# Weight pieces moved behind the next chunk's input split, with the first tiles and the tail reordered

## The edit

Of the pieces of chunks 3 to 6, nine are taken from between gates and `hg` and stand in a new list, `LATE`, behind the split of the next chunk's x (VectorE) and behind the copies of this chunk's output (ScalarE). The language ids are loaded from GpSimd's queue and not from ScalarE's. ScalarE does one SiLU of a single column before layer 1. In slots 0 and 1 some operations of ScalarE and VectorE change places, and TensorE does two of the four steps of one base product (six matmuls) ahead of the rank parts. In the tail the second half of the last tile's down product is done before the middle part of the first half.

```diff
@@ -44,7 +44,9 @@
 NP = len(PIECES)
 NSTAGE = 4
 
-BEHIND = (1, 3, 0, 3, 4, 4, 4, 0)
+BEHIND = (1, 3, 0, 2, 2, 1, 1, 0)
+
+LATE = (0, 0, 0, 1, 2, 3, 3, 0)
 STORES = {"bdn": 2, "bgu": 1}
 
 
@@ -99,6 +101,7 @@
         batch_sb = sb("batch_sb", [1, BATCH], I32)
         t_own = sb("t_own", [P, NA, 2, R1])
         td_own = sb("td_own", [P, NA, R1])
+        one_silu = sb("one_silu", [P, 1])
 
 
         splitting = ExitStack()
@@ -240,13 +243,18 @@
         z_last_landed = [sem(f"z_last_landed{fb}") for fb in range(NB)]
         last_turned = sem("last_turned")
         last_hi_done, last_lo_done, last_landed = sem("last_hi_done"), sem("last_lo_done"), sem("last_landed")
-        last_bd_landed, last_added, last_stored = sem("last_bd_landed"), sem("last_added"), sem("last_stored")
+        last_bd_landed, last_added = sem("last_bd_landed"), sem("last_added")
+        last_stored = sem("last_stored")
 
         block = ctx.enter_context(nc.Block())
 
         def pieces_of(c):
-            first = sum(BEHIND[:c])
+            first = sum(BEHIND[:c]) + sum(LATE[:c])
             return range(first, first + BEHIND[c])
+
+        def late_pieces_of(c):
+            first = pieces_of(c).stop
+            return range(first, first + LATE[c])
 
         def a_parts():
 
@@ -340,7 +348,7 @@
                     sp.wait_ge(x_lo_done, KD * (c + 2))
                     load_wd(2 * (c - NCH + 4))
                     load_wd(2 * (c - NCH + 4) + 1)
-                for n in pieces_of(c + 1):
+                for n in (*late_pieces_of(c), *pieces_of(c + 1)):
                     store_piece(n)
             sp.wait_ge(named_landed, 16)
             for s in range(2):
@@ -399,6 +407,9 @@
                                     pattern=[[-1, P]], channel_multiplier=1).then_inc(consts_done, 1)
             nc.gpsimd.affine_select(out=lower[:], in_=lower[:], compare_op=ALU.is_gt, fill=0.0, base=0,
                                     pattern=[[1, E0], [-1, E0]], channel_multiplier=0).then_inc(consts_done, 1)
+            for j in range(P // SEQ):
+                pool.dma_start(lang_sb[SEQ * j:SEQ * (j + 1), :],
+                               lang[j:j + 1].to_broadcast([SEQ, NCH * SUB])).then_inc(lang_landed, 16)
             nc.gpsimd.memset(earlier[:], 1.0).then_inc(consts_step, 1)
             nc.gpsimd.memset(upto[:], 1.0).then_inc(consts_step, 1)
             nc.gpsimd.iota(ids_col0[:], [[0, 1]], base=0, channel_multiplier=1).then_inc(plan_consts, 1)
@@ -486,9 +497,6 @@
             def load_x(c):
                 act.dma_start(x_in[c % 2][:], x_v[:, :, c * N:(c + 1) * N]).then_inc(x_landed[c % 2], 16)
 
-            for j in range(P // SEQ):
-                act.dma_start(lang_sb[SEQ * j:SEQ * (j + 1), :],
-                              lang[j:j + 1].to_broadcast([SEQ, NCH * SUB])).then_inc(lang_landed, 16)
             for k in range(KD):
                 act.wait_ge(x_first_landed[k], 16)
                 nc.scalar.copy(x_hi[:, k], x_in[0][:, k]).then_inc(x_hi_done, 1)
@@ -582,9 +590,14 @@
                 for m in range(KD):
                     act.wait_ge(l0_summed, KD * c + m + 1)
                     nc.scalar.copy(y_out[:, :, m], acc[:, m].rearrange("p (b t) -> p b t", b=PCH)).then_inc(x1_ready, 1)
+                for n in late_pieces_of(c):
+                    split_hi(n)
                 if c + 3 < NCH:
                     act.wait_ge(x_lo_done, KD * (c + 2))
                     load_x(c + 3)
+
+            nc.scalar.activation(one_silu[:], ident[:, 0:1], ACT.Silu)
+
             def silu(i, s, fb):
 
                 n, par = NB * i + fb, (s + fb) % 2
@@ -652,8 +665,8 @@
                 if at == 0:
                     for q in WD_ORDER[:4]:
                         split_wd_hi(q)
+                    silu(0, s, 0)
                     a_hi(1)
-                    silu(0, s, 0)
                     split_wd_hi(0)
                     silu(0, s, 1)
                     split_wd_hi(1)
@@ -970,6 +983,8 @@
                     for k in range(KD):
                         dve.wait_ge(x_hi_done, KD * c + KD + k + 1)
                         lo(x_lo[:, k], x_in[(c + 1) % 2][:, k], x_hi[:, k], x_lo_done)
+                for n in late_pieces_of(c):
+                    split_lo(n)
             dve.wait_ge(own_done, 2)
 
             def own_t(i, s):
@@ -1078,15 +1093,15 @@
 
             def slot(i, s, at):
                 if at == 0:
-                    split_wd_lo(2)
                     own_t(0, s)
                     turn_t(0)
+                    split_wd_lo(2)
                     split_wd_lo(3)
                     split_wd_lo(4)
                     split_wd_lo(5)
                     dve.wait_ge(y_zeroed, 1)
+                    hidden(0, s, 0, at)
                     a_lo(1)
-                    hidden(0, s, 0, at)
                     split_wd_lo(0)
                     hidden(0, s, 1, at)
                     split_wd_lo(1)
@@ -1198,13 +1213,13 @@
 
             pe.wait_ge(split_lo_done, NP)
 
-            def base(i, s, fb, g):
+            def base(i, s, fb, g, k0=0, k1=KD):
 
                 at = AW + 2 * FO[fb] + g * FN[fb]
                 first = 0 if fb == 0 and g == 0 else at
                 cols = slice(first, at + FN[fb])
                 bank = (gate_ps, up_ps)[g][(s + fb) % 2][:, 0:at + FN[fb] - first]
-                for k in range(KD):
+                for k in range(k0, k1):
                     mm = product(bank, (xs[s][0][:, k], xs[s][1][:, k]), (wg_hi[:, k, cols], wg_lo[:, k, cols]), k == 0, False)
                 return mm
 
@@ -1245,7 +1260,7 @@
             def last_down(f0, f1, h):
 
 
-                pe.wait_ge(last_lo_done, 1 if f0 == FT[0][0] else 2 if f0 == FT[2][0] else 3)
+                pe.wait_ge(last_lo_done, 1 if f0 < FT[1][0] else 2 if f0 >= FT[2][0] else 3)
                 for f in range(f0, f1):
                     for part, w in ((last_hi, 2 * f), (last_hi, 2 * f + 1), (last_lo, 2 * f)):
                         mm = nc.tensor.matmul(last_ps[h], part[:, f], wd[:, w, h * DH:(h + 1) * DH],
@@ -1275,6 +1290,12 @@
                     base(i, s, 0, 1)
                     after(pe, silu_done, NB * i)
                     base(i, s, 1, 0)
+                    if at < 2:
+
+                        if at == 0:
+                            pe.wait_ge(x1_ready, KD * NCH)
+                        after(pe, h1_done, NB * i)
+                        base(i, s, 1, 1, 0, 2)
                     pe.wait_ge(t_turned, i + 1)
                     rank_part(i, s, 0, 0, gate_summed)
                     rank_part(i, s, 0, 1, up_summed)
@@ -1282,7 +1303,7 @@
                         pe.wait_ge(x1_ready, KD * NCH)
                     rank_part(i, s, 1, 0, gate_summed)
                     after(pe, h1_done, NB * i)
-                    base(i, s, 1, 1)
+                    base(i, s, 1, 1, 2 if at < 2 else 0)
                     rank_part(i, s, 1, 1, up_summed)
                     if at >= 2:
                         low_rank_out(i - 2, down_ps, bd_sb, bd_landed, 64 * (i - 2) + 64)
@@ -1300,15 +1321,17 @@
                     last_down(0, FT[0][1], 0)
                     last_down(FT[2][0], NF, 0)
                     turn_last_td(i - 2)
-                    last_down(FT[1][0], FT[1][1], 0)
+
                     pe.wait_ge(adn_lo_done, NT)
                     last_down(0, FT[0][1], 1)
-                    low_rank_out(NT - 2, down_ps, bd_sb, bd_landed, 64 * (NT - 1))
                     pe.wait_ge(adn_lo_done, NT + 1)
                     last_down(FT[2][0], NF, 1)
                     last_down(FT[1][0], FT[1][1], 1).then_inc(down_summed, 1)
+                    low_rank_out(NT - 2, down_ps, bd_sb, bd_landed, 64 * (NT - 1))
+                    last_down(FT[1][0], FT[1][1] - 1, 0)
                 if at == NT + 1:
                     turn_last_td(i - 2)
+                    last_down(FT[1][1] - 1, FT[1][1], 0)
                     low_rank_out(NT - 1, last_ps, last_bd, last_bd_landed, 64)
 
             slots(pe, slot)
```

## What the kernel has to compute

```python
# layer 0: base matrix and 8 experts of rank 16, the best two per token
logits = x @ Wr.T + 5 * one_hot(language)
gates  = softmax over the two largest logits
x = x + x @ W.T + 2 * sum_e gates[e] * (x @ A[e].T) @ B[e].T
# layer 1: gated MLP, F = 1376, each matrix with a rank-16 adapter chosen per sequence
gate = x @ W_gate.T + 0.5 * (x @ A_gate[a].T) @ B_gate[a].T
up   = x @ W_up.T   + 0.5 * (x @ A_up[a].T) @ B_up[a].T
act  = silu(gate) * up
x = x + act @ W_down.T + 0.5 * (act @ A_down[a].T) @ B_down[a].T
```

## Baseline

| | |
|---|---|
| median of 3 runs | 976.84 us (975.72 to 977.81) |
| the profiled execution, time and span | 974.43 us, 972.6 us |
| TensorE busy | 960.0 us (99%) |
| VectorE, ScalarE, GpSimd busy | 661.2, 209.1, 233.2 us |
| granted TensorE clock, mean | 0.999 of full speed |
| TensorE busy in 80 to 100, 100 to 120, 160 to 172 us | 19.52, 19.23, 11.19 us |
| VectorE's gates of chunk 4 ready; TensorE turns them | 91.05 us; 96.22 us |

### One profiled run, no edit

How to read it: one execution, slowest core, us unless ns; L and a number is a source line. 1 busy time by engine, 2 the same in 40 slices (tenths; PEclk the granted TensorE clock), 3 DMA queues, 4 the chain that set the end, 5 groups by cost and what they waited for, 6 DMA issues and landing times.

```text
span 972.6 us, 19243 instructions
## 1 busy us (share of the span) xinstructions
PE 960.0 (99%) x5358; PEld 861.6 (89%) x5358; DVE 661.2 (68%) x2072; ACT 209.1 (21%) x349; POOL 233.2 (24%) x449
## 2 busy tenths in 40 slices
PE   8999999999999999999999999999999999999997
PEld 6888788899999999999999999999999999999997
DVE  6877765877766666666666666667666666667662
ACT  4424443411111111111111111111111111111110
POOL 2001100122222222132222222222222222222112
PEclk9999999999999999999999999999999999999999
DMA  8747777656566655566666566565555655556543
GB/s 284 245 166 179 223 307 237 203 172 184 175 179 183 182 176 174 177 187 181 184 184 184 173 184 183 177 177 178 174 178 179 178 173 172 171 173 181 171 136 85
DMA packets 95267, 180.14 MB, mean 185 GB/s; under 512 B 22723, under 2 KB 56260, under 8 KB 93956
## 3 DMA queue, kind: packets, MB, share of 16 engines
q1 hardware_dynamic: 49008, 84.41, 28.7%
q10 hardware_dynamic: 29284, 53.07, 17.6%
q0 software_dynamic: 16944, 42.30, 14.8%
HBM read 125.03 MB, written 54.66 MB: 185 GB/s over the span
## 4 chain that ended last, share of the span: by engine, by line
PE 91%; DVE 3%; DMA 3%; issue 1%; ACT 1%; SPq 0%; DVEq 0%; ACTq 0%
PE acc L1233 26%; PE rot L1139 9%; PE rot L1140 9%; PE rot L1141 9%; PE acc L1139 6%; PE acc L1140 6%; PE acc L1141 6%; PE aux L1139 4%; PE aux L1140 4%; PE aux L1141 4%; PE rot L1217 2%; DMA stage<-wgu 2%; PE aux L1217 1%; PE acc L1217 1%; DMA x_scratch<-y_out 0%
## 5 line engine op out<-in xcount | busy, mean ns | idle before, releaser
L1233 PE MATMUL acc<-wd,z_hi 128*128 128x272 f32 x1364 | 226.7, 288 | 0.0
L1233 PEld LDWEIGHTS acc<-wd,z_hi 128*128 128x128 f32 x1364 | 195.4, 189 | 0.7
L1139 PE MATMUL rot<-wg,xs_hi 128*128 128x480 f32 (+3 forms) x384 | 144.1, 375 | 0.4 <-ACT s_sb L594 0.4
L1140 PE MATMUL rot<-wg,xs_hi 128*128 128x480 f32 (+3 forms) x384 | 144.0, 375 | 0.0
L1141 PE MATMUL rot<-wg,xs_lo 128*128 128x480 f32 (+3 forms) x384 | 143.5, 374 | 0.0
L1233 PE MATMUL acc<-wd,z_lo 128*128 128x272 f32 x682 | 140.8, 288 | 0.0
L997 DVE STREAM_TRANSPOSE t_blocks<-t_rep 32x64 f32<-32x64 f32 x512 | 120.9, 236 | 7.7
L1233 PEld LDWEIGHTS acc<-wd,z_lo 128*128 128x128 f32 x682 | 106.2, 188 | 0.0
L475 POOL DMA_DIRECT2D out<-res x124 | 62.2, 502 | 181.9 <-DVE res L1057 164.3
L443 POOL DMA_DIRECT2D xt_in<-x_scratch x128 | 69.0, 539 | 148.4 <-issue 148.4
L1008 DVE STREAM_TRANSPOSE t_blocks<-td_rep 32x32 f32<-32x32 f32 x480 | 97.4, 203 | 7.2
(11 more groups left out here) (236 smaller groups left out, 1600.7 us busy)
## 6 DMA issues: line engine op xcount, KB each, us to landing
act_scratch<-y ACTq DMA_DIRECT2D x31, 704.0 KB, 4.3
z<-act_scratch ACTq DMA_DIRECT2D x124, 176.0 KB, 3.7
b_sb<-b_scratch SPq DMA_DIRECT2D x128, 128.0 KB, 2.5
b_sb<-b_scratch SPq DMA_DIRECT2D x128, 120.0 KB, 2.4
b_sb<-b_scratch SPq DMA_DIRECT2D x128, 96.0 KB, 2.5
x_scratch<-y_out SPq DMA_DIRECT2D x8, 1024.0 KB, 8.2
xt_in<-x_scratch POOLq DMA_DIRECT2D x128, 64.0 KB, 2.4
xt_scratch<-yx POOLq DMA_DIRECT2D x32, 256.0 KB, 2.3
```

The costliest lines, as they stand in the source:

```text
L1139: nc.tensor.matmul(out, wh, xh, start=first, stop=False, skip_group_check=True)
L1140: nc.tensor.matmul(out, wh, xl, start=False, stop=False, skip_group_check=True)
L1233: mm = nc.tensor.matmul(down_ps[h], part[:, f], wd[:, w, h * DH:(h + 1) * DH], start=(f == 0 and part is z_hi and w == 0), stop=False, ski ...
```

## Measured

Slower: a run takes 0.77% more time than it did.

The changed kernel took 985.05 us (median of six runs, 983.72 to 985.30) against 977.28 us for the kernel before (six runs, 975.72 to 978.64): ratio 1.0077, 95% interval 1.0064 to 1.0090. It is 7.8 us slower where 3.3 us less was forecast.

A forecast was written before the change was run, and what follows sets the result against it. The prediction took TensorE to bound the kernel, so only its gaps could be won: 1.2 + 1.6 + 0.5 = 3.3 us, to about 973.5 us, range 971.7 to 975.6.

The forecast's parts named there:

- the sum: Whole kernel: TensorE's gaps alone, 1.2 us in chunk 4, 1.6 in the first tiles, 0.5 in the tail, 3.3 us.
- the step that failed: Whole kernel: TensorE is busy for 960 of 972.6 us, so only its few gaps can be won.
- 1.2 us won in chunk 4: Chunk 4: TensorE's wait for gated hidden values behind a late weight piece goes, about 1.2 us.
- a rival: Chunks 5 to 7: late pieces delay gates, TensorE stands 1.5 us each; about 978.5 us; slower by over 0.2%: 0.06.
- The first tiles: Start of layer 1: most of TensorE's waits for transposed rank values and the first SiLU come back, 1.6 us.
- The tail: Last two tiles: second-last tile's rank product comes some 1.8 us sooner, but its additions come first; net about 0.5 us.

## Review

### Why the prediction was wrong

The kernel was forecast at 973.5 us, 3.3 us faster, and measured 985.05 us against 977.28 us. Two causes made it slower: a small new tile that moved the tiles behind it in memory, worth 6.0 us alone, and the late pieces, worth 5.7 us. Small gains elsewhere took some of it back.

**The one-column tile (not in the sum at all).** The sum was made of TensorE's gaps alone, on the ground that "the matrix work is the same before and after". It is, but its speed is not. The tile for the early SiLU takes 32 bytes and moves the tiles declared behind it. The kernel before with an unused column in that place took 981.06 us against 975.05 us, +6.0 us, and ran at the pace of the changed kernel, 25.23 us a slot in place of 25.07 us. The changed kernel with that tile widened to 64 bytes took 976.75 us, a ratio of 1.0023 to the kernel before where the changed kernel's is 1.0077, with slots of 24.95 us. This is the main cause, if by little, and the step that failed is the first: that a kernel with TensorE busy for 99% of its span can change by its gaps alone. The 72 base products of a slot took 15.46 us in place of 15.30 us at the full clock. Why the place matters was not found. With an unused column behind `xs`, so that `b_sb` and `xs` stay and only the tiles behind them move, a slot takes 25.13 us: the place of both groups seems to count.

**The late pieces (seen, with the wrong mechanism and too small a chance).** The forecast counted 1.2 us won in chunk 4 and feared that TensorE would stand for the gates of chunks 5 to 7, to 978.5 us, in a rival to which, with all else that is slower, it gave 0.06. The 1.2 us came, and the gates were never waited for: layer 0 ended 1.8 us sooner. What was missed is what a piece does after it is split. It frees one of four stage buffers for the piece four places on, and the last piece's store frees the space into which the x of layer 1's first tile, tile 0, is loaded. Each move to a later place was handed on through the buffers: the last piece was split at 144.17 us in place of 133.25 us, tile 0's load went from 141.80 to 154.73 us, and TensorE stood for 5.3 us and then ran twelve products at the lower clock, 2.2 us more. With all nine pieces put back between gates and `hg`, in the version with the 64-byte tile, the wait and the lower clock went and the time fell from 976.75 to 971.07 us, so they cost 5.7 us net. With only the three of chunk 6 put back the wait moved to chunk 6 (4.6 us) and the time stayed at 985.10 us: by then the delay was already in the buffers.

**The first tiles (right mechanism, oversized).** 1.6 us were expected from the early SiLU, the order of VectorE and the six products ahead of the rank parts. The waits of 0.8, 0.5 and 0.4 us went. But TensorE then arrived early at tile 1 and stood 0.9 us (1.1 us in the version without late pieces). The trace gives this wait as "issue", which names no engine, but it ends 0.1 us after VectorE has the low part of tile 1's x ready. From tile 0 to tile 2 the gain was 1.0 us.

**The tail (the term right, the end elsewhere).** 0.5 us were expected. From VectorE's `td_own` of the second-last tile to its last addition the trace has 10.6 us after (966.51 to 977.11) and 11.2 us before (957.32 to 968.48), so that came. But the second-last tile's additions, which began 5.1 us ahead of the last tile's, now begin 2.7 us ahead. Its four stores, from GpSimd's queue, begin 8.57 us behind that `td_own` in place of 6.80 us. These are its stores (POOL) and the last tile's (SPq), before and then after:

```profile
964.12 2.27 POOL L475 DMA_DIRECT2D out<-res  x4 [8.23 <-DVE res L1057]
968.65 1.91 SPq L388 DMA_DIRECT2D out<-s_sb  x4
```

```profile
975.08 2.27 POOL L486 DMA_DIRECT2D out<-res  x4 [9.71 <-DVE res L1072]
977.28 1.90 SPq L396 DMA_DIRECT2D out<-s_sb  x4
```

The end follows GpSimd. In all eight traces GpSimd waits until its last store has landed and then spends 4.2 us in a DRAIN instruction, which is in the trace but not in the timelines: 967.93 to 972.17 us before, 978.94 to 983.18 us after. SyncE is through at 972.39 us before, 0.2 us behind GpSimd, but at 981.02 us after, 2.2 us ahead of it. The span ends 0.2 us after the later of the two. So the sooner last addition could gain nothing once GpSimd's stores came later. From `t_own` of tile 31 to the end it is 48.4 us in place of 46.9 us (47.1 us in the kernel before with the unused column), a loss in place of a gain. No run undid the tail alone, so its cost rests on the traces.

The parts add up in the profiled executions: -1.8 in layer 0, +7.4 at the entry into tile 0, -1.0 in the first tiles, +4.6 in the steady tiles, +1.5 in the tail, together 10.7 us of 10.8. The timed difference is 7.8 us, since the kernel before ran 2.9 us over its profiled execution there.

What the rest of the change is worth shows in the version with the 64-byte tile and no late pieces: 971.07 us against 975.30 us for the kernel before, 4.2 us faster. By the traces 3.5 of the 3.9 us between the two spans lie in the steady tiles, which only the place of the tiles changed. Layer 0 and the way into tile 0 give 0.4 us, the first tiles 1.3 us, and the tail takes 1.3 us back. So the reorderings kept there are worth less than half a microsecond together. That this version lands below the forecast of 973.5 us it owes to the place of its tiles, which was not in the sum.

### What to carry to other kernels

A declared tile is a change to every tile behind it. When a kernel is at 99% of one engine, compare the start-to-start time of the same instruction in a steady stretch before looking at waits, and try a new small tile at more than one size or place. Padded to 64 bytes it left the steady tiles 0.12 us a slot faster than without it; the end of the memory was not tried.

Work moved later in a ring of buffers can delay not its own consumer but the load that needs its buffer next (here four places on), and whatever waits for the buffers to be free for good. Follow the last piece to the end before pricing the first. And when a store leaves the critical chain, ask how long its engine takes to finish behind it, since this kernel ended with the slower of GpSimd and SyncE and not with the last addition.

### What the runs showed of the hardware that was not expected

- The pace of this kernel's steady matmul stream depended on where tiles lie in SBUF, with the same instructions and a granted clock of 1.00. Twelve products of 480 columns took 2.56 us, or 2.64 us with the tiles behind one point 32 bytes further on. The Trainium skill (SBUF — State Buffer, Operand start alignment) allows an operand at any multiple of its element size and says of this that it is about legality, not speed. Every placement here ran, and the slot took 25.07, 25.23 or 24.95 us for 0, 32 or 64 bytes.
- GpSimd took longer to come to the end than SyncE. With the new tail the span ended 6.0 to 6.1 us after the last of GpSimd's stores was issued, with the old one 2.0 to 2.1 us after the last of SyncE's (and 6.2 us after GpSimd's), though both kinds have 64 KB and land in about the same time (1.9 and 1.6 us in the DMA view). In all eight traces GpSimd's DRAIN behind its last store takes 4.2 us, and SyncE's 0.1 us. Why it takes so long was not found.
- An idle stretch of 5.3 us before tile 0 cost 2.2 us more in twelve products at the lower clock.
